# Moving the rounding of expert weights around the exponentials in an attention and mixture-of-experts kernel

## Chip, cores and metric

The kernel runs on all 8 cores of one Trainium2 chip. Each core works on two of the sixteen sequences, and no core waits for another. The metric is the device time in microseconds of the slowest core.

## What is computed

Each token (16 sequences of 256 tokens, 128 wide) goes through attention with relative positions and then a mixture of 8 experts, each with a layer norm behind its residual sum. All of it is float32.

```python
AC = jnp.einsum('bhid,bhjd->bhij', q + u_bias[None, :, None, :], k)
BD = jnp.einsum('bhid,hjd->bhij', q + v_bias[None, :, None, :], rp)
attn = jax.nn.softmax((AC + _rel_shift(BD)) * scale, axis=-1)      # 16 heads of 8
x = _layernorm(x + jnp.einsum('bhij,bhjd->bhid', attn, v))
gate_scores = jax.nn.softmax(x @ Wg + bg, axis=-1)                 # the 2 best of 8 are kept
h = jax.nn.relu(jnp.einsum('bnd,edf->ebnf', x, W1) + b1)           # 8 experts, 128 -> 512
eo = jnp.einsum('ebnf,efd->ebnd', h, W2) + b2                      # 512 -> 128
x = _layernorm(x + top_2_of(gate_scores) * eo)
```

## The kernel before, in words

**Two stages.** The attention runs in 16 score steps (STEPS), each for 64 query rows of 4 heads and both sequences; every 4 steps (PART_STEPS) make a part, and every 2 steps (SCORE_STEPS) share one set of key rows and relative rows. Behind them comes the expert stage, 64 chunks (ALL_CHUNKS): 8 experts of 4 chunks for each half of the tokens. The order on each engine is written out by hand, and semaphores tie the engines together.

**One score step s.** TensorE multiplies keys by key rows (`content`, L403), turns the probabilities of step s-2 (`turn_probs`, L435), in every fourth step multiplies them by the values (L451), and adds the relative products (`relative`, L420). VectorE takes the row maxima (L797), ScalarE the exponentials (`take_exps`, L967). ScalarE and VectorE each copy one half of the turned probabilities to SBUF (L944 and L700). TensorE's `content(s)` waits for the exponentials of step s-2, and `turn_probs(s-2)` waits for these and for both copies of step s-3.

**Rows for coming steps.** In even steps GpSimd spreads the queries of the next set into key rows (`spread_keys`, L276), which TensorE needs two steps on, and VectorE does the same for the relative rows (L672). GpSimd's spreading in step s waits for the scores of step s-1, since it writes a buffer that these read.

**Expert weights.** Sixteen matrices (8 of W1, then 8 of W2) are split in a rounded high part and a low part, since products of fp32r operands run faster than those of f32. SyncE loads matrix k into one of 8 raw buffers (L316); for k of 8 and more it first waits for the low product of matrix k-8. ScalarE rounds it (`round_weights`, L955, a CAST of 128x512), and GpSimd subtracts high from raw (L343), a low product. `WEIGHTS_AT` says which matrices go with which step: ScalarE rounds them behind the exponentials of the step, in step 14 ahead of them; GpSimd makes their low products behind the key rows of that step. GpSimd works strictly in this order, so key rows of step s stand behind all low products of the steps before.

**The first layer norm of the first half.** In step 11 VectorE adds the residual (`add_residual`, L740) and takes the moments (L719, L723). ScalarE takes the first root (`take_root(1)`, L976) at the end of its step 11, which needs another activation table; the exponentials of step 12 then need theirs back. In step 12 VectorE normalises (`normalise`, L731, x_sb) behind its relative rows, TensorE turns x_sb at the end of step 13 (L470), ScalarE rounds it (L980), VectorE splits it (L746, L747), and the gates follow.

Of the kernel before, what the change touches and what calls it, by code (L numbers as in the profile page):

```python
# [7 lines left out]
F32 = mybir.dt.float32  # L8
F32R = mybir.dt.float32r
ALU = mybir.AluOpType  # L10
# [39 lines left out]
STEPS = PARTS * PART_STEPS  # L50
# [18 lines left out]
RAW = 8  # L69
# [3 lines left out]
def attention_moe_kernel(nc, w_tok, wT, queries_in, table_in, later_in, small_in, bg, W1, W2, out):  # L73
    with ExitStack() as whole:
        def sem(name):
            return whole.enter_context(nc.semaphore(name))

        def alloc(name, shape, dt=F32, stack=whole):
            return stack.enter_context(nc.sbuf_tensor(name, shape, dt))
# [22 lines left out]
        raw = alloc("raw", [P, RAW, F])  # L102
# [95 lines left out]
        w_high = sem("w_high")  # L198
        w_low = sem("w_low")
# [37 lines left out]
        def scores_at(s):  # L237
# [5 lines left out]

        TABLE_COPIES_STEP = 0, 10, 15, 18, 21, 24

        WEIGHTS_AT = {2: (0,), 4: (1,), 5: (2,), 6: (3,), 7: (4, 5), 8: (6,), 9: (7, 8), 10: (9,), 11: (10, 11),
                      12: (12,), 13: (13, 14), 14: (15,)}

        def tables_until(sg):
            return 1 + sg * TABLE_COPIES  # L250
# [8 lines left out]
        def weight_parts(k):  # L259
            e = k % E  # L260
            return (w1h, w1l) if k < E else (w2h, w2l), e
# [10 lines left out]
        def spread_keys(engine, rows, first, end):  # L272

            n, q = end - first, rows // SG * P
            src = q_key[:, rows % SG, q + first:q + end].bitcast(F32)
            return engine.tensor_tensor(key_rows[:, rows % 2, first:end],  # L276
                                        src.unsqueeze(2).to_broadcast([P, n, SH, NB]),
                                        key_mask.unsqueeze(1).to_broadcast([P, n, SH, NB]), ALU.mult)
# [9 lines left out]
        def by_dve(n):  # L288
            return n % LOW_BY_DVE == 1
# [6 lines left out]
        def low_part(engine, n):  # L296
            return engine.tensor_tensor(h_low[:, n % HBUF, :], h_full[:, n % FBUF, :],  # L297
                                        h_high[:, n % HBUF, :].bitcast(F32), ALU.subtract)

        with nc.Block() as block:  # L300
            @block.sync
            def _(sp):
                sp.dma_start(first_in[:], queries_in).then_inc(first_loaded, 16)
                sp.dma_start(table_sb[:], table_in).then_inc(table_loaded, 16)
                sp.dma_start(wtok_sb[:], w_tok.rearrange("t p d -> p t d")).then_inc(wtok_loaded, 16)
                sp.dma_start(small[:], small_in).then_inc(more_loaded, 16)
                sp.dma_start(bg_sb[:], bg.partition_broadcast(P)).then_inc(more_loaded, 16)
                for k in range(2 * E):
                    slot = k % RAW
                    if k >= RAW:  # L310

                        sp.wait_ge(w_low, k - RAW + 1)
                    e = k % E
                    src = W1[e] if k < E else W2[e].rearrange("(c p) d -> p c d", p=P)
                    dst = raw[:, slot, :] if k < E else raw[:, slot, :].rearrange("p (c d) -> p c d", c=FC)
                    sp.dma_start(dst, src).then_inc(raw_loaded[slot], 16)  # L316
                for half in range(PASSES):
                    tiles = slice(half * NB, (half + 1) * NB)
                    sp.wait_ge(out_ready, half + 1)
                    sp.dma_start(out[tiles].rearrange("t p d -> p t d"), out_sb[:, tiles]).then_inc(out_stored, 16)  # L320
                sp.wait_ge(out_stored, 16 * PASSES)

            @block.gpsimd
            def _(pool):
                nc.gpsimd.memset(eps[:], EPS).then_inc(eps_set, 1)
                nc.gpsimd.memset(table[:, 1:], 0.0).then_inc(table_zeroed, 1)
                nc.gpsimd.memset(values[:], 0.0).then_inc(values_zeroed, 1)
                pool.wait_ge(values_zeroed, 1)
                nc.gpsimd.memset(values[:, :, :, DH:DH + 1], 1.0).then_inc(values_ones, 1)


                for s in range(STEPS - 1):
                    rows = s // SCORE_STEPS + 1
                    if s % SCORE_STEPS == 0 and s < STEPS - SCORE_STEPS:

                        pool.wait_ge(q_low, min(rows, SG - 1) + 2)
                        if s:
                            pool.wait_ge(scores_done, s)
                        spread_keys(nc.gpsimd, rows, 0, P).then_inc(key_rows_made, 1)
                    for k in WEIGHTS_AT.get(s, ()):  # L340
                        pool.wait_ge(w_high, k + 1)
                        (high, low), e = weight_parts(k)
                        nc.gpsimd.tensor_tensor(low[:, e, :], raw[:, k % RAW, :], high[:, e, :].bitcast(F32),  # L343
                                                ALU.subtract).then_inc(w_low, 1)


                for n in range(ALL_CHUNKS):
                    if not by_dve(n):
                        pool.wait_ge(h_high_done, n + 1)
                        low_part(nc.gpsimd, n).then_inc(low_by_pool, 1)  # L350
# [546 lines left out]
            def _(act):  # L897
# [6 lines left out]
                def high_queries(sg, i0, i1):  # L904
                    act.wait_ge(q_done, sg + 1)
                    src = ps[:, Q_BANK[sg], :].rearrange("p (b i) -> p b i", b=NB)[:, :, i0:i1]
                    nc.scalar.activation(q_key[:, sg, i0:i1].rearrange("p i b -> p b i"), src, ACT.Identity,
                                         bias=bias[:, 0, sg:sg + 1], scale=1.0).then_inc(q_high, 1)
# [30 lines left out]
                def copy_turned(e):  # L939
                    act.wait_ge(turned, e + 1)  # L940
                    if e >= PART_STEPS and e % PART_STEPS == 0:

                        act.wait_ge(pv_done, e // PART_STEPS)
                    nc.scalar.copy(probs_view(e, 0), turned_view(0)).then_inc(copied[0], 1)  # L944

                def copy_heads(part):
                    act.wait_ge(pv_done, part + 1)
                    if part:
                        act.wait_ge(o_turned, part)
                    nc.scalar.copy(o_sb[:].rearrange("p q i -> p (q i)"), ps[:, O_BANK, :]).then_inc(o_copied, 1)  # L950

                def round_weights(k):
                    act.wait_ge(raw_loaded[k % RAW], 16 * (k // RAW + 1))
                    (high, _), e = weight_parts(k)
                    nc.scalar.copy(high[:, e, :], raw[:, k % RAW, :]).then_inc(w_high, 1)  # L955
# [22 lines left out]
                def round_tokens(half):  # L978
                    act.wait_ge(x_turned, half + 1)
                    nc.scalar.copy(xh[:, half, :], ps[:, XT_BANK, 0:PTOK]).then_inc(x_high, 1)  # L980
# [6 lines left out]
                for s in range(STEPS - 1):  # L987
                    if s >= LAG_T:
                        copy_turned(s - LAG_T)
                    if s >= LAG_T + PART_STEPS and (s - LAG_T) % PART_STEPS == 0:  # L990
                        copy_heads((s - LAG_T) // PART_STEPS - 1)
                    if s == 0:
                        high_queries(1, 0, L)
                        for sg in range(2, SG):
                            high_keys(sg)
                    if s in (1, 3):
                        high_queries(2 + s // 2, 0, L)
                    if s == PART_STEPS + 1:
                        act.wait_ge(v_done, 1)
                        act.wait_ge(values_ones, 1)  # L1000
                        nc.scalar.copy(values[:, :, :, 0:DH],
                                       ps[:, V_BANK, :].rearrange("p (t h d) -> p t h d", t=TILES, h=H)).then_inc(
                                           v_copied, 1)
                    if s == STEPS - 2:
                        for k in WEIGHTS_AT[s]:
                            round_weights(k)
                    take_exps(s)
                    if s == LAST_PART + 2:
                        gate_exps(0)
                    if s < len(TABLE_COPIES_STEP) - 2:  # L1010
                        copy_tables(s + 1)
                    if s < STEPS - 2:
                        for k in WEIGHTS_AT.get(s, ()):
                            round_weights(k)
                    if s == LAST_PART - 1:
                        take_root(1)
                    if s == LAST_PART + 1:
                        round_tokens(0)
# [96 lines left out]
```

## Time and profile before

| | us |
|---|---|
| median of 3 runs | 164.65 |
| lowest and highest | 149.66, 165.05 |
| the profiled execution | 149.81 |
| its span on the slowest core (core 1) | 148.0 |
| spans of the eight cores | 147.0 to 148.0 |
| TensorE busy | 137.9 (93%) |
| VectorE busy | 108.9 (74%) |
| ScalarE busy | 99.0 (67%) |
| GpSimd busy | 75.7 (51%) |
| mean granted TensorE clock, core 1 | 0.986 |

The span runs from the first to the last instruction of a core; the profiled execution's own time holds a little more around it. A busy time counts what an engine executes, not what it waits for, and matmuls overlap, so that the start of one group to the start of the next says more than a group's own duration. In a timeline each line is one instruction or a few alike: start, time, engine, line, operation, output and input, count. Brackets give the idle time ahead of it and what ended that.

### The profile page before, as it was taken

How to read it: one execution, taken by the hardware profiler on the slowest of the kernel's cores; microseconds unless marked ns; L12 is line 12 of the kernel's file. 1: busy time of each engine (PE TensorE's matmuls, PEld its weight loads, DVE VectorE, ACT ScalarE, POOL GpSimd, SP SyncE). 2: the span in 40 equal slices, each digit the busy share in tenths (PEclk: the TensorE clock that was granted, in tenths of full speed). 3: DMA queues.
4: the chain of work that ended last, by engine and by line, in shares of the span. 5: the costliest groups of instructions: out<-in, count | busy, mean ns of one | idle time of the engine just before them, and what ended most of it. 6: DMA issues, size and time to landing. Idle time of an engine off the chain costs nothing.

```text
span 148.0 us, 5069 instructions; the slowest of 8 cores (147.0 to 148.0 us)
## 1 busy us (share of the span) xinstructions
PE 137.9 (93%) x2088; PEld 121.3 (82%) x2088; DVE 108.9 (74%) x252; ACT 99.0 (67%) x229; POOL 75.7 (51%) x79
## 2 busy tenths in 40 slices
PE   7999999999999979998899999999999998999940
PEld 7465779688888969897799898999989987999920
DVE  0097988675275670777947799998988999999952
ACT  4178987966746667469966595688769665786510
POOL 8100540443353795736839016466876456866720
PEclk9999999999999999999999999999999999999995
DMA  4897000020220242200000000000000000001001
GB/s 143 192 276 259 22 0 4 9 69 0 75 75 27 66 124 75 78 0 4 0 4 4 0 0 4 9 0 0 2 4 0 0 0 0 4 0 40 0 0 35
DMA packets 7335, 5.95 MB, mean 40 GB/s; under 512 B 656, under 2 KB 6032, under 8 KB 7312
## 3 DMA queue, kind: packets, MB, share of 16 engines
q1 hardware_dynamic: 7024, 5.24, 12.2%
q10 hardware_dynamic: 288, 0.39, 1.1%
q8 instruction: 16, 0.26, 0.8%
q14 instruction: 7, 0.06, 0.1%
HBM read 5.37 MB, written 0.26 MB: 38 GB/s over the span
## 4 chain that ended last, share of the span: by engine, by line
PE 63%; DVE 18%; issue 9%; POOL 4%; ACT 3%; DVEq 0%; ACTq 0%
PE ps L420 17%; PE ps L403 10%; PE ps L435 8%; DVE h_high L849 6%; PE ps L451 5%; DVE x_sb L861 4%; PE ps L359 3%; PE ps L488 3%; PE ps L583 2%; PE ps L584 2%; PE ps L585 2%; PE ps L600 2%; POOL key_rows L276 2%; PE ps L597 2%; PE ps L598 2%
## 5 line engine op out<-in xcount | busy, mean ns | idle before, releaser
L297 POOL TENSOR_TENSOR h_low<-h_full,h_high 128x256 fp32r<-128x256 f32 x48 | 35.8, 765 | 24.3 <-DVE h_high L849 24.3
L1041 ACT ACTIVATE h_full<-ps,small 128x256 f32<-128x256 f32 x64 | 29.1, 477 | 13.7 <-PE ps L585 9.7
L967 ACT ACTIVATE probs<-ps,neg_max 128x256 f32<-128x256 f32 x64 | 25.1, 477 | 15.9 <-DVE neg_max L797 15.9
L420 PE MATMUL ps<-table,rel_rows 128*32 128x194 f32 (+59 forms) x1024 | 31.9, 275 | 0.0
L420 PEld LDWEIGHTS ps<-table,rel_rows 128*32 128x32 f32 x1024 | 24.9, 110 | 5.8 <-issue 1.8
L797 DVE TENSOR_REDUCE neg_max<-ps 128x4 f32<-128x1024 f32 x15 | 18.3, 1223 | 10.8 <-PE ps L420 10.7
L276 POOL TENSOR_TENSOR key_rows<-q_key,first_in 128x1024 fp32r<-128x1024 f32 x7 | 16.2, 2314 | 15.1 <-DVE q_key L655 15.1
L849 DVE CAST h_high<-h_full 128x256 fp32r<-128x256 f32 x64 | 21.3, 359 | 2.0 <-ACT h_full L1041 1.7
L403 PE MATMUL ps<-keys,key_rows 128*128 128x256 f32 x128 | 19.4, 294 | 0.8 <-POOL key_rows L276 0.8
L403 PEld LDWEIGHTS ps<-keys,key_rows 128*128 128x128 f32 x128 | 16.3, 189 | 4.1 <-issue 3.8
L343 POOL TENSOR_TENSOR w1l<-raw,w1h 128x512 fp32r<-128x512 f32 x8 | 10.2, 1281 | 18.3 <-ACT w1h L955 18.3
L583 PE MATMUL ps<-xh,w1h 128*128 128x256 f32 x64 | 19.2, 301 | 0.0
L597 PE MATMUL ps<-h_high,w2h 128*128 128x256 f32 x64 | 18.5, 289 | 0.0
L600 PE MATMUL ps<-h_low,w2h 128*128 128x256 f32 x64 | 18.2, 284 | 0.3 <-POOL h_low L297 0.3
L585 PE MATMUL ps<-xh,w1l 128*128 128x256 f32 x64 | 18.0, 282 | 0.0
L584 PE MATMUL ps<-xl,w1h 128*128 128x256 f32 x64 | 18.0, 281 | 0.0
L598 PE MATMUL ps<-h_high,w2l 128*128 128x256 f32 x64 | 17.9, 280 | 0.0
L700 DVE COPY probsT<-ps 128x512 f32<-128x512 f32 x17 | 11.5, 683 | 8.2 <-PE ps L451 6.4
L435 PE MATMUL ps<-later,probs 128*128 128x128 f32 x128 | 16.6, 273 | 0.6 <-issue 0.6
L435 PEld LDWEIGHTS ps<-later,probs 128*128 128x128 f32 x128 | 14.3, 141 | 1.0 <-issue 0.8
L343 POOL TENSOR_TENSOR w2l<-raw,w2h 128x512 fp32r<-128x512 f32 x8 | 10.1, 1285 | 7.7 <-ACT w2h L955 7.7
L600 PEld LDWEIGHTS ps<-h_low,w2h 128*128 128x128 f32 x64 | 12.1, 188 | 0.6 <-POOL h_low L297 0.5
(91 smaller groups left out, 237.2 us busy)
## 6 DMA issues: line engine op xcount, KB each, us to landing
raw<-W_dram SPq DMA_DIRECT2D x16, 256.0 KB, 6.1
table_sb<-table_in_dram SPq DMA_DIRECT2D x1, 320.5 KB, 6.5
wT_sb<-wT_dram ACTq DMA_DIRECT2D x1, 256.0 KB, 3.4
wtok_sb<-w_tok_dram SPq DMA_DIRECT2D x1, 256.0 KB, 7.8
out_dram<-out_sb SPq DMA_DIRECT2D x2, 128.0 KB, 2.1
first_in<-queries_in_dram SPq DMA_DIRECT2D x1, 152.0 KB, 3.2
later<-later_in_dram ACTq DMA_DIRECT2D x1, 128.0 KB, 6.8
small<-small_in_dram SPq DMA_DIRECT2D x1, 28.0 KB, 5.5
```

The source lines that it names most:

```text
L297: return engine.tensor_tensor(h_low[:, n % HBUF, :], h_full[:, n % FBUF, :], h_high[:, n % HBUF, :].bitcast(F32), ALU.subtract)
L403: nc.tensor.matmul(ps[:, bank, cols], rows.rearrange("p i h b -> p (i h b)"), keys[:, sg, k, :], start=k == 0 and t % 2 == 0, stop=False)
L420: last = nc.tensor.matmul(ps[g * STRIP:g * STRIP + n * SR, bank, cols.start + j0:cols.start + j1], lhs, table[:, sg, window:window + j1 - ...
L435: last = nc.tensor.transpose(ps[:, T_BANK + jh, t * P:(t + 1) * P], probs[:, e % 2, t, jh * P:(jh + 1) * P], ident)
L583: nc.tensor.matmul(o, w1h[:, e, part], xh[:, half, :], start=True, stop=False)
L584: nc.tensor.matmul(o, w1h[:, e, part], xl[:, half, :], start=False, stop=False)
L585: nc.tensor.matmul(o, w1l[:, e, part], xh[:, half, :], start=False, stop=True).then_inc(h_done, 1)
L597: nc.tensor.matmul(o, high, h_high[:, m % HBUF, :], start=c == 0, stop=False)
L600: nc.tensor.matmul(o, high, h_low[:, m % HBUF, :], start=False, stop=c == FC - 1).then_inc(h_used, 1)
L849: nc.vector.tensor_copy(h_high[:, n % HBUF, :], h_full[:, n % FBUF, :]).then_inc(h_high_done, 1)
L967: last = nc.scalar.activation(probs[:, s % 2, t, :], ps[:, bank, cols], ACT.Exp, bias=neg_max[:, s % 2, t:t + 1], scale=1.0)
L1041: nc.scalar.activation(h_full[:, n % FBUF, :], ps[:, h_bank(n), 0:PTOK], ACT.Relu, bias=b1_sb[:, n % CHUNKS:n % CHUNKS + 1], scale=1.0).th ...
```

## The change

The one table `WEIGHTS_AT`, up to two matrices for a step, is replaced by two tables with at most one each: `AHEAD_OF_EXPS` for roundings in front of the step's exponentials, and `BEHIND_EXPS` for those behind them. Steps 7, 9, 11, 13 and 14 have one ahead alone, steps 4, 6, 8 and 10 have one on either side, and steps 2, 5 and 12 one behind. GpSimd makes the low products in the same order, ahead before behind, at the same place behind its key rows. Most matrices are rounded a step earlier than before (4 in step 6 in place of 7, 10 in step 10 in place of 11); no step has two behind its exponentials, and none stands between the exponentials of step 11 and the root.

```diff
-        WEIGHTS_AT = {2: (0,), 4: (1,), 5: (2,), 6: (3,), 7: (4, 5), 8: (6,), 9: (7, 8), 10: (9,), 11: (10, 11),
-                      12: (12,), 13: (13, 14), 14: (15,)}
+        AHEAD_OF_EXPS = {4: 1, 6: 4, 7: 6, 8: 7, 9: 9, 10: 10, 11: 12, 13: 14, 14: 15}
+        BEHIND_EXPS = {2: 0, 4: 2, 5: 3, 6: 5, 8: 8, 10: 11, 12: 13}
@@ GpSimd, in step s, behind spread_keys
-                    for k in WEIGHTS_AT.get(s, ()):
-                        pool.wait_ge(w_high, k + 1)
-                        (high, low), e = weight_parts(k)
-                        nc.gpsimd.tensor_tensor(low[:, e, :], raw[:, k % RAW, :], high[:, e, :].bitcast(F32),
-                                                ALU.subtract).then_inc(w_low, 1)
+                    for weights in AHEAD_OF_EXPS, BEHIND_EXPS:
+                        if s in weights:
+                            k = weights[s]
+                            pool.wait_ge(w_high, k + 1)
+                            (high, low), e = weight_parts(k)
+                            nc.gpsimd.tensor_tensor(low[:, e, :], raw[:, k % RAW, :], high[:, e, :].bitcast(F32),
+                                                    ALU.subtract).then_inc(w_low, 1)
@@ ScalarE, in step s
-                    if s == STEPS - 2:
-                        for k in WEIGHTS_AT[s]:
-                            round_weights(k)
+                    if s in AHEAD_OF_EXPS:
+                        round_weights(AHEAD_OF_EXPS[s])
                     take_exps(s)
                     if s == LAST_PART + 2:
                         gate_exps(0)
                     if s < len(TABLE_COPIES_STEP) - 2:
                         copy_tables(s + 1)
-                    if s < STEPS - 2:
-                        for k in WEIGHTS_AT.get(s, ()):
-                            round_weights(k)
+                    if s in BEHIND_EXPS:
+                        round_weights(BEHIND_EXPS[s])
```

## Rows read from the trace of the kernel before

**Rows 1.** Busy times by stretch, the expert stage: engine busy (instructions), PE clock, DMA

```profile
84.00:141.00 57.00, 55.16 (x515) 53.42 (x507) 53.34 (x164) 40.08 (x92) 35.24 (x48) 1.00 0.01 4
```

**Rows 2.** Timeline of TensorE, steps 9 to 13

```profile
51.91 2.02 PE L420 MATMUL ps<-table,rel_rows 128*32 128x196 f32 x64
54.76 1.19 PE L403 MATMUL ps<-keys,key_rows 128*128 128x256 f32 x8 [0.82 <-POOL key_rows L276]
...
60.40 1.22 PE L403 MATMUL ps<-keys,key_rows 128*128 128x256 f32 x8
...
62.42 2.03 PE L420 MATMUL ps<-table,rel_rows 128*32 128x196 f32 x64
64.38 0.66 PE L463 MATMUL ps<-later,o_sb 128*128 128x128 f32 x4
...
68.69 1.22 PE L403 MATMUL ps<-keys,key_rows 128*128 128x256 f32 x8
70.55 1.06 PE L435 MATMUL ps<-later,probs 128*128 128x128 f32 x8 [0.65 <-issue]
71.55 2.02 PE L420 MATMUL ps<-table,rel_rows 128*32 128x196 f32 x64
73.82 0.44 PE L470 MATMUL ps<-later,x_sb 128*128 128x128 f32 x2 [0.25 <-DVE x_sb L731]
```

**Rows 3.** Timeline of GpSimd, steps 7 to 12

```profile
49.12 2.52 POOL L343 TENSOR_TENSOR w1l<-raw,w1h 128x512 fp32r<-128x512 f32 x2 [2.63 <-ACT w1h L955]
51.60 3.01 POOL L276 TENSOR_TENSOR key_rows<-q_key,first_in 128x1024 fp32r<-128x1024 f32 x1
...
63.95 1.27 POOL L343 TENSOR_TENSOR w2l<-raw,w2h 128x512 fp32r<-128x512 f32 x1 [2.02 <-ACT w2h L955]
...
70.41 3.01 POOL L276 TENSOR_TENSOR key_rows<-q_key,first_in 128x1024 fp32r<-128x1024 f32 x1
```

**Rows 4.** Timeline of ScalarE, steps 4, 11 and 12, and the third root

```profile
32.53 1.57 ACT L967 ACTIVATE probs<-ps,neg_max 128x256 f32<-128x256 f32 x4 [1.19 <-DVE neg_max L797]
...
67.22 1.15 ACT L955 CAST w2h<-raw 128x512 fp32r<-128x512 f32 x2
68.39 1.28 ACT L976 ACT_TABLE_LOAD   x1
...
69.89 0.56 ACT L944 COPY probsT<-ps 128x512 f32<-128x512 f32 x1
...
71.77 1.57 ACT L967 ACTIVATE probs<-ps,neg_max 128x256 f32<-128x256 f32 x4
...
129.28 1.28 ACT L976 ACT_TABLE_LOAD   x1
130.97 0.29 ACT L976 ACTIVATE root<-mv,eps 128x2 f32<-128x2 f32 x1 [0.41 <-DVE mv L723]
```

**Rows 5.** Timeline of VectorE, steps 6 to 12, and the last layer norm

```profile
42.94 1.22 DVE L672 TENSOR_TENSOR rel_rows<-q_rel,first_in 128x1024 f32<-128x1024 f32 x1
...
45.71 1.23 DVE L797 TENSOR_REDUCE neg_max<-ps 128x4 f32<-128x1024 f32 x1 [0.95 <-PE ps L420]
...
51.17 1.56 DVE L672 TENSOR_TENSOR rel_rows<-q_rel,first_in 128x1024 f32<-128x1024 f32 x1
...
66.34 0.42 DVE L740 TENSOR_TENSOR attn<-attn,wtok_sb 128x256 f32<-128x256 f32 x1
...
67.42 0.66 DVE L700 COPY probsT<-ps 128x512 f32<-128x512 f32 x1
...
69.97 1.57 DVE L672 TENSOR_TENSOR rel_rows<-q_rel,first_in 128x1024 f32<-128x1024 f32 x1
...
71.64 2.12 DVE L731 TENSOR_SCALAR x_sb<-attn,mv,rstd 128x128 f32<-128x128 f32 x2
...
144.85 0.60 DVE L731 TENSOR_SCALAR out_sb<-x_sb,mv,rstd 128x128 f32<-128x128 f32 x2
```

**Rows 6.** DMA issues of the page: size, median us from issue to landing

```profile
raw<-W_dram SPq DMA_DIRECT2D x16, 256.0 KB, 6.1
```

## The prediction

> **What bounds the kernel now.** I read the granted clock and busy shares by stretch first. In the expert stage, 84 to 141 us, TensorE is busy 55.16 of 57 us at full granted clock [rows 1]: the stage runs at its matmul stream, and whatever brings its start forward brings the end forward. The change touches nothing there. So the question is how long TensorE stands still in the sixteen score steps, 20 to 84 us. TensorE's timeline [rows 2] shows the pattern: content products, then eight transposes, then relative products. In step 11 the first two take 62.42 - 60.40 = 2.02 us from start to start, and the third takes 64.38 - 62.42 = 1.96. Against this pattern three places are late:
>
> (a) Step 10's content products start at 54.76, where 51.91 + 1.96 = 53.87 was possible: 0.89 late, idle time ended by GpSimd's key rows.
> (b) In step 13 content and transposes take 71.55 - 68.69 = 2.86 in place of 2.02: 0.84 late, at the transposes (70.55).
> (c) The transposes of x_sb start at 73.82, where 71.55 + 1.96 = 73.51 was possible: 0.31 late, ended by VectorE's x_sb.
>
> Together 2.04 us from start to start; the three idle times that the rows print add up to 0.82 + 0.65 + 0.25 = 1.72. All three lead back to where weights are rounded.
>
> (a) The key rows for step 10 are GpSimd's product at 51.60 [rows 3]. They wait in GpSimd's order behind the low products of weights 4 and 5, whose high parts ScalarE makes behind the exponentials of step 7, so that the pair starts only at 49.12.
> (b) ScalarE rounds weights 10 and 11 at 67.22 for 1.15 us, and only then come the table load (68.39, 1.28), the root, and the copy of turned probabilities at 69.89, ending 70.45 [rows 4]. That copy is one that step 13's transposes wait for; they start at 70.55.
> (c) VectorE's relative rows start at 69.97 and take 1.57, against 1.22 in step 6; GpSimd's key rows behind them take 3.01; and x_sb, issued at 71.64, takes 2.12 where the same form takes 0.60 at the end of the kernel [rows 3, 5]. Its end comes after GpSimd's end, 70.41 + 3.01 = 73.42. So one engine's operation stands while the other's runs.
>
> **The change, part by part.** The sixteen roundings and sixteen low products stay; no instruction, DMA or byte is added. Only places change.
>
> Eight more roundings are put ahead of exponentials (steps 4, 6 to 11, 13; step 14 had its one). A pair of casts takes 67.22 to about 68.37, so each is some 0.5 us from start to start and 0.65 in full. ScalarE's idle time in front of the exponentials, waiting for VectorE's maxima, is 1.19 us in step 4 [rows 4], the least of these steps. I cost these eight at 0, because this wait hides them. Without the cover each would cost at most 0.65. Their data: the raw loads take 6.1 us at the median [rows 6]; those of weights 8 to 15 are released by the low products of weights 0 to 7, and all of these come at their old time or earlier, a step or more ahead of need. SyncE's queue holds nothing else until the output. 0.
>
> (a) Weights 4 and 5 are now rounded around step 6's exponentials and 6 ahead of step 7's. Step 7's exponentials ended shortly before 48.4, so weight 6's high part is there by about 46.5. Its low product takes half of 51.60 - 49.12 = 2.48, that is 1.24, and ends near 47.8. The key rows then run from 47.8 to 50.8 even at the long 3.01, against a need at 53.87. Gain 0.89. I looked for what is late next: step 10 also waits for the exponentials of step 8, relative rows started at 51.17 [rows 5], and copies of step 7, and none reaches 53.87.
>
> Even-step low products can now meet VectorE's relative rows (steps 4, 6, 8, 10). The row of 51.17 shows what such a meeting costs VectorE: 1.56 - 1.22 = 0.34; the longest would be a whole product, 1.28. In step 6 I expect about 1.0: the low product of weight 4 follows key rows and lies where relative rows start. The relative rows are for a step two further on, and what they push back, the copy and the next maxima, has cover: before the maxima of 45.71 VectorE stands idle for 0.95 [rows 5]. So 0, at worst 1.28 - 0.95 = 0.3.
>
> (b) With 10 and 11 gone from behind step 11's exponentials, the table load can start at 67.22 in place of 68.39, as far as the moments are done: they follow the residual sum of 66.34 by 1.08 us (it is followed by the copy at 67.42) [rows 5]. At the third root the load of 129.28 ends 0.41 us before the root starts [rows 4]: loads are issued ahead of that wait. So the root and the copy come 1.17 us earlier, the copy ends at 69.28, and content products end at about 68.69 + 1.05. The stall of 0.84 goes.
>
> (c) GpSimd's low products now end earlier: 11's follows step 10's exponentials, as 9's did at 63.95, 12's follows at 65.19, and key rows at 66.43 instead of 70.41, ending before 69.5. Relative rows at 69.97 then run free (1.22), and x_sb takes 0.6 from about 71.3: ready at 71.9, against TensorE's need at 73.51 - 0.84 = 72.67. The stall of 0.31 goes. Weight 13's product follows step 12's exponentials, as 12's did, so it starts after x_sb. (These times are on the old axis; from step 10 on all are 0.89 earlier.)
>
> Step 14's content products wait for the exponentials of step 12. Those start at 71.77 now, 1.32 behind the copy's end, with their table load between; with the copy 1.17 earlier they may start at 70.60 and end at 72.1, ahead of need (72.7). No new stall.
>
> Sum: 2.04 by the starts, 1.72 by the idle times. I take 1.9, nearer the starts, since those are what the next products follow. Profiled execution: 149.81 us, of which 148.0 are the span. 149.81 - 1.9 = **147.9 us**. The median of the three runs shown, 164.65, lies 9.9% above; 149.66, the lowest, is the execution this sum speaks of. In share the gain is 1.3%.
>
> **Where a rule speaks against this.** The sum in (c) leaves a close meeting. VectorE's residual sum starts at 66.34. GpSimd, on the same axis, would start its key rows at 66.43, directly behind weight 12's low product. The operand ports show in the rows as taken in turn: x_sb stood until the key rows were done [rows 3, 5]. If VectorE asks first it goes first and GpSimd is delayed by 0.4 us, which costs nothing. At 51.17 and 69.97 VectorE was already waiting when a product ended, and went before the next. If GpSimd is first, the sum stands for the key rows' own time, about 1.9: the 3.01 of 70.41 less the 71.54 - 70.41 = 1.13 in which relative rows still ran. The margin is 0.09 us.
> The Trainium skill (SBUF — State Buffer, Who interferes with whom) says that a VectorE instruction with two SBUF inputs and a GpSimd one reading SBUF hold a shared port pair exclusively, and that issue order decides who blocks. The trace agrees: 2.12 for 0.60.
>
> **The rivals.**
> *R1, the port is lost.* The key rows get in front of the residual sum. The moments end at 67.42 + 2.0 = 69.4; with the table load ahead of the wait, the root starts there, and the copy ends 0.76 later, at about 70.25, 0.2 before the old 70.45. So (b) brings only 0.2; VectorE's maxima, relative rows and x_sb also come some 1.2 later than in the forecast, x_sb at about 73.2 against a need of 73.3, so (a) and (c) stay. Gain 0.89 + 0.2 + 0.3 = 1.4: 148.4 us. For it: the margin. Against: VectorE won twice.
> *R2, only (a) goes.* Something else holds step 13, such as VectorE's copy or the maxima, or the expert stage gives part back: gain 0.9, 148.9 us. For it: a wait for several semaphores is named after one. Against: ScalarE's copy ends 0.1 before the transposes.
> *R3, no gain.* The stalls at the key rows only move to an exponential or a copy: 149.8. Against: the slack above.
> *R4, a late root (slower).* As R1, but the key rows stretch to the long 3.01 and the load sits behind the moments. Then the moments end at 67.42 + 3.0 = 70.4, the root starts at 71.7, the copy ends at 72.5, and the reloaded exponentials start at 72.5 + 1.3 = 73.8 and end at 75.4. Step 14, which started soon after 73.82 + 0.2, starts at 75.4: 1.4 late on the old axis, and 0.89 is still gained at (a): 150.3 us. It decides once the root starts 1.6 us later than its old 69.67: its start plus 0.78, 1.32 and 1.57 then passes 74.0 + 0.89. Against: the load of 129.28.
>
> **How the numbers follow.** Forecast 0.52, R1 0.24, R2 0.12, R3 0.07, R4 0.05. The forecast's own range is 147.5 to 148.3. Both bounds of the sum, R1 and R2 are within 147.1 to 149.3; below lies only an expert stage that itself shortens, by up to 0.7; R3 and R4 are left out. No case reaches 2% (3 us), about what a measurement of this kernel can tell from no change: faster 0.07 for an expert stage that falls into better step, within 0.90, slower 0.03.
>
> **What would show it.** (a) Key rows that start near 48 us and no idle time ahead of step 10's content products. (b) No cast between step 11's exponentials and the table load, and transposes of step 13 about 1.05 us behind their content products. (c) x_sb at 0.6 us in place of 2.12. The port: a residual sum of 0.42 us (forecast) or over 2 us (R1). It is wrong if TensorE's stretches from 20 to 84 us show a new idle time, if exponentials start late behind a cast, or if the expert stage takes longer than before.

## The result and the profile after

Against the kernel before, the comparable runs give a ratio of 0.9886, with a 95% interval of 0.9858 to 0.9914: 1.3 to 2.1 us of 149.8. The profiled execution took 147.57 us in place of 149.81, its longest core 145.7 in place of 148.0, and the medians of the eight spans are 145.6 and 147.65, 2.05 apart. Forecast: 1.9 us, and with it a ratio of 0.987. The gain is clear of no change, and below 2%. (Some executions of every kernel here take about 164 us; only the others, called comparable, are used, and so the plain median of the six runs, 148.22, says little.)

First the expert stage, 57 us long as in [rows 1], in the busy times by stretch (stretch, length, then busy time of TensorE, its weight loads, VectorE, ScalarE and GpSimd with the number of instructions, granted clock, DMA):

```profile
82.00:139.00 57.00, 55.15 (x504) 53.44 (x505) 53.12 (x163) 40.15 (x92) 35.50 (x48) 1.00 0.01 4
```

TensorE is busy for 55.15 us, against 55.16 before. The stage is as dense as it was and only starts earlier. Lines of the kernel after are 2 higher than before from L343 (now L345) to ScalarE's root (L976, now L978), and the same at L276, L297 and L1041.

The timeline of the kernel after, TensorE in steps 9 to 13, answers [rows 2]:

```profile
51.66 2.02 PE L422 MATMUL ps<-table,rel_rows 128*32 128x196 f32 x64
53.60 1.22 PE L405 MATMUL ps<-keys,key_rows 128*128 128x256 f32 x8
...
67.57 1.21 PE L405 MATMUL ps<-keys,key_rows 128*128 128x256 f32 x8
68.63 1.06 PE L437 MATMUL ps<-later,probs 128*128 128x128 f32 x8
69.62 2.02 PE L422 MATMUL ps<-table,rel_rows 128*32 128x196 f32 x64
71.57 0.44 PE L472 MATMUL ps<-later,x_sb 128*128 128x128 f32 x2
```

No bracket is left. From step 9's relative products to step 10's content products are 53.60 - 51.66 = 1.94 us, where the kernel before took 2.85. Step 13 takes 69.62 - 67.57 = 2.05 for content and transposes (2.86), and the transposes of x_sb follow 1.95 behind the relative products (2.27). That is 0.91 + 0.81 + 0.32 = 2.04 us.

The timeline of the other engines in the kernel after, GpSimd, ScalarE and VectorE, answers [rows 3 to 5]:

```profile
44.96 2.54 POOL L345 TENSOR_TENSOR w1l<-raw,w1h 128x512 fp32r<-128x512 f32 x2 [1.24 <-ACT w1h L957]
47.45 2.04 POOL L276 TENSOR_TENSOR key_rows<-q_key,first_in 128x1024 fp32r<-128x1024 f32 x1
...
65.32 2.22 POOL L276 TENSOR_TENSOR key_rows<-q_key,first_in 128x1024 fp32r<-128x1024 f32 x1
...
32.27 1.57 ACT L969 ACTIVATE probs<-ps,neg_max 128x256 f32<-128x256 f32 x4 [0.65 <-DVE neg_max L799]
...
66.46 1.28 ACT L978 ACT_TABLE_LOAD   x1 [0.23 <-DVE mv L725]
...
67.96 0.57 ACT L946 COPY probsT<-ps 128x512 f32<-128x512 f32 x1
...
42.69 2.12 DVE L674 TENSOR_TENSOR rel_rows<-q_rel,first_in 128x1024 f32<-128x1024 f32 x1
...
45.45 1.23 DVE L799 TENSOR_REDUCE neg_max<-ps 128x4 f32<-128x1024 f32 x1
...
65.22 0.42 DVE L742 TENSOR_TENSOR attn<-attn,wtok_sb 128x256 f32<-128x256 f32 x1
...
68.85 1.22 DVE L674 TENSOR_TENSOR rel_rows<-q_rel,first_in 128x1024 f32<-128x1024 f32 x1
...
70.18 0.60 DVE L733 TENSOR_SCALAR x_sb<-attn,mv,rstd 128x128 f32<-128x128 f32 x2
```

The reader is to see four things. The key rows of step 8 start at 47.45 and are done four microseconds ahead of TensorE. Those of step 12 start at 65.32, 0.10 behind VectorE's residual sum (65.22), and take 2.22 in place of 2.04: VectorE won the close meeting, and it did so on all eight cores of this execution, each time by 0.08 to 0.10 us. x_sb takes 0.60 in place of 2.12. And the table load of the first root has a wait in its bracket: it started only when the moments were done, 0.23 us after ScalarE was free. That last one contradicts a step of the prediction.

### The profile page after: what moved, and what is told of

Read it like the earlier page. It is cut to its first block, busy times and chain, and to the rows that moved or that the text cites. A ratio compares the mean times of both kernels' runs of the same rounds, so it can differ in the third digit from the quotient of the medians.

```text
span 145.7 us, 5069 instructions; the slowest of 8 cores (144.9 to 145.7 us)
## 1 busy us (share of the span) xinstructions
PE 137.3 (94%) x2088; PEld 121.4 (83%) x2088; DVE 108.1 (74%) x252; ACT 99.3 (68%) x229; POOL 74.0 (51%) x79
## 4 chain that ended last, share of the span: by engine, by line
PE 72%; DVE 15%; issue 7%; ACT 2%; POOL 1%; DVEq 1%; ACTq 0%
PE ps L422 21%; PE ps L405 12%; PE ps L437 10%; DVE h_high L851 6%; PE ps L453 5%; DVE x_sb L863 4%; PE ps L361 3%; PE ps L490 3%; PE ps L585 2%; PE ps L587 2%; PE ps L586 2%; PE ps L602 2%; PE ps L599 2%; PE ps L600 2%; PE ps L465 1%
## 5 line engine op out<-in xcount | busy, mean ns | idle before, releaser
L297 POOL TENSOR_TENSOR h_low<-h_full,h_high 128x256 fp32r<-128x256 f32 x48 | 35.8, 766 | 24.7 <-DVE h_high L851 24.7
L1041 ACT ACTIVATE h_full<-ps,small 128x256 f32<-128x256 f32 x64 | 29.1, 478 | 13.6 <-PE ps L587 9.5
L276 POOL TENSOR_TENSOR key_rows<-q_key,first_in 128x1024 fp32r<-128x1024 f32 x7 | 14.4, 2057 | 14.7 <-DVE q_key L657 14.7
L345 POOL TENSOR_TENSOR w2l<-raw,w2h 128x512 fp32r<-128x512 f32 x8 | 10.2, 1287 | 13.8 <-ACT w2h L957 13.8
L345 POOL TENSOR_TENSOR w1l<-raw,w1h 128x512 fp32r<-128x512 f32 x8 | 10.2, 1287 | 11.6 <-ACT w1h L957 11.6
```

What stands on the lines that cost most here:

```text
L1041: nc.scalar.activation(h_full[:, n % FBUF, :], ps[:, h_bank(n), 0:PTOK], ACT.Relu, bias=b1_sb[:, n % CHUNKS:n % CHUNKS + 1], scale=1.0).th ...
```

## The experiments

Ratios are to the kernel before; "after" has 0.989. A bracket with "issue" is idle time in which the profile shows nothing that the engine waited for.

### Stall (a) alone

```diff
-        ... 6: (3,), 7: (4, 5), ...
+        ... 6: (3, 4), 7: (5,), ...
```

> The kernel before with weight 4 rounded behind the exponentials of step 6 in place of step 7; nothing else moved. My theory: only stall (a) goes, the content products of step 10 start 0.89 us earlier, while the transposes of step 13 still start about 1.85 us behind their content products (before: 70.55 - 68.69 = 1.86) and x_sb still takes about 2.1 us. Execution 0.89 us shorter than before, ratio 0.994. Rival, the three gains are not independent (what is gained at step 10 is lost at step 13): no gain, ratio 1.000. Rival, (a) carries the whole change: ratio 0.989.

Measured: ratio 0.9931 (0.9905 to 0.9956). The timeline of this kernel, GpSimd and TensorE:

```profile
50.19 2.02 POOL L276 TENSOR_TENSOR key_rows<-q_key,first_in 128x1024 fp32r<-128x1024 f32 x1
...
69.52 1.06 PE L435 MATMUL ps<-later,probs 128*128 128x128 f32 x8 [0.65 <-issue]
...
72.78 0.44 PE L470 MATMUL ps<-later,x_sb 128*128 128x128 f32 x2 [0.24 <-DVE x_sb L731]
```

One weight moved by one step takes the key rows out of TensorE's way; the brackets of (b) and (c) stand as before. (a) is 0.7 to 1.4 us by the times. Both rivals fall: 1.000 and 0.989 lie outside the interval.

### Stalls (b) and (c) without (a)

```diff
-        ... 10: (9,), 11: (10, 11), 12: (12,), ...
+        ... 10: (9, 10), 11: (), 12: (11, 12), ...
```

> The kernel before with weight 10 rounded behind the exponentials of step 10 and weight 11 behind those of step 12, so that no rounding and no low product of step 11 is left; steps 2 to 9 as before. My theory: stall (a) stays (key rows of step 8 for 3.0 us, 0.82 us idle ahead of step 10), stalls (b) and (c) go: transposes of step 13 about 1.06 us behind their content products, x_sb 0.6 us. Execution 0.84 + 0.31 = 1.15 us shorter than before, ratio 0.992. Rival (R2 of the prediction), step 13 is held by something else: ratio 1.000 to 0.998.

Measured: 0.9941 (0.9911 to 0.9971), 0.9 us in place of 1.15; the interval, 0.4 to 1.3 us, holds both, so only the trace tells what is missing. Timeline of this kernel, TensorE in steps 13 and 14, and ScalarE:

```profile
68.83 1.22 PE L403 MATMUL ps<-keys,key_rows 128*128 128x256 f32 x8
69.88 1.06 PE L435 MATMUL ps<-later,probs 128*128 128x128 f32 x8
...
73.02 1.19 PE L403 MATMUL ps<-keys,key_rows 128*128 128x256 f32 x8
74.28 1.07 PE L435 MATMUL ps<-later,probs 128*128 128x128 f32 x8
...
73.57 0.61 ACT L944 COPY probsT<-ps 128x512 f32<-128x512 f32 x1
```

Both stalls are gone. But content and transposes of step 14 lie 74.28 - 73.02 = 1.26 apart in place of 1.05: the two casts that I had put behind step 12's exponentials push the copy to 73.57, and the transposes start 0.10 behind its end. 1.15 less this 0.21 is 0.94. Two casts behind the reloaded exponentials are not free; after the change only one stands there.

### (b) put back on ScalarE alone

```diff
+        spare = alloc("spare", [P, 3, F], F32R)
...
                     take_exps(s)
+                    if s == LAST_PART - 1:
+                        for i in range(2):
+                            nc.scalar.copy(spare[:, i, :], raw[:, 12 % RAW, :])
```

> The kernel after, with two more casts of 128x512 on ScalarE between the exponentials of step 11 and the first root, into a spare tile that nobody reads; GpSimd and VectorE as after. My theory: ScalarE's own order makes stall (b): table load 0.8 us later (two casts of 0.51 each, less the 0.23 us that the load waited for the moments), transposes of step 13 start about 0.8 us late, x_sb still 0.6 us. Execution 0.8 us longer than after (ratio to before 0.994). Rival, (b) came from VectorE or GpSimd: equal to after, ratio 0.989.

(`LAST_PART - 1` is step 11.) Measured: 0.9920 (0.9892 to 0.9948), some 0.5 us over after. Timeline:

```profile
66.33 1.15 ACT L1012 CAST spare<-raw 128x512 fp32r<-128x512 f32 x2
67.49 1.28 ACT L979 ACT_TABLE_LOAD   x1
...
69.65 1.06 PE L438 MATMUL ps<-later,probs 128*128 128x128 f32 x8 [0.64 <-issue]
...
70.40 0.60 DVE L734 TENSOR_SCALAR x_sb<-attn,mv,rstd 128x128 f32<-128x128 f32 x2
```

The bracket of (b) is back at its old size, and x_sb stays at 0.60. So ScalarE's order ahead of the root is the cause of (b), and not of (c). By starts TensorE is 0.80 late, as expected; the ratio's interval includes that.

### (c) put back on GpSimd alone

```diff
+        spare = alloc("spare", [P, 3, F], F32R)
...
+                        for i in range(3 if s == STEPS - 4 else 0):
+                            nc.gpsimd.tensor_tensor(spare[:, i, :], raw[:, 12 % RAW, :],
+                                                    w2h[:, 12 - E, :].bitcast(F32), ALU.subtract)
                         pool.wait_ge(q_low, min(rows, SG - 1) + 2)
```

> The kernel after, with three more low products on GpSimd (into a spare tile that nobody reads) ahead of the key rows of step 12, so that these start near 69.0 us as they did relative to VectorE's relative rows in the kernel before; ScalarE as after. My theory: key rows take about 3.0 us, relative rows of step 12 some 1.3 to 1.6, x_sb about 2 us in place of 0.60, and TensorE stands 0.7 to 0.8 us ahead of the transposes of x_sb: execution about 0.8 us longer than after (ratio to before 0.994). Rival, VectorE was late for the root and not for GpSimd: x_sb stays at 0.6 us and the execution equals after, 0.989.

(`STEPS - 4` is step 12.) Measured: 1.0089 (1.0052 to 1.0126), 3 us over after, almost four times the 0.8 expected. x_sb is late by the key rows, as expected; but TensorE's idle time is 1.96 us in place of 0.7 to 0.8, and a lower clock follows it. Timeline of this kernel, GpSimd, VectorE and TensorE:

```profile
69.45 3.01 POOL L277 TENSOR_TENSOR key_rows<-q_key,first_in 128x1024 fp32r<-128x1024 f32 x1
72.42 2.52 POOL L349 TENSOR_TENSOR w2l<-raw,w2h 128x512 fp32r<-128x512 f32 x2
...
69.08 1.50 DVE L678 TENSOR_TENSOR rel_rows<-q_rel,first_in 128x1024 f32<-128x1024 f32 x1
...
73.83 0.44 PE L476 MATMUL ps<-later,x_sb 128*128 128x128 f32 x2 [1.96 <-DVE x_sb L737]
...
75.05 1.80 PE L441 MATMUL ps<-later,probs 128*128 128x128 f32 x8
```

The two instructions of x_sb by themselves, from the view of that tile (shortest, median and longest in ns):

```profile
L737 DVE TENSOR_SCALAR x_sb<-attn,mv,rstd x2: 1302/1580/1857, 70.7 to 72.5; 128x128 f32<-128x128 f32 x2
```

The first stands for the key rows (1.86). The second is issued at 72.5, just behind GpSimd's next product (72.42), and stands for that too (1.30 in place of 0.34). That makes 1.96 us of idle time. And the busy times by stretch show what came behind it (the granted clock is the number after GpSimd's; 1.00 stands for 2.4 GHz, 0.50 for 1.2):

```profile
75.00:76.00 1.00, 1.00 (x7) 1.00 (x7) 0.50 (x1) 0.47 (x2) 0.00 (x0) 0.58 0.06 16
76.00:77.00 1.00, 1.00 (x9) 0.65 (x12) 0.00 (x0) 1.00 (x5) 0.00 (x0) 0.50 0.00 0
```

The granted clock fell from 2.4 to 1.2 GHz until some point between 78 and 79 us. This happened on five of eight cores, with spans of 148.9 to 149.3; on cores 1, 4 and 7, with the same idle time of 1.95 or 1.96, it stayed up, and their spans are 146.9 to 147.8. A core on which it fell has a mean granted clock of 0.978 to 0.982. The kernel's two other comparable runs have one such core and three, and not the same ones.

### Late key rows with nothing queued behind them

The three spare products stay, and beside them:

```diff
-        AHEAD_OF_EXPS = {..., 11: 12, 13: 14, 14: 15}
-        BEHIND_EXPS = {..., 10: 11, 12: 13}
+        AHEAD_OF_EXPS = {..., 11: 12, 14: 14}
+        BEHIND_EXPS = {..., 10: 11, 13: 13, 14: 15}
```

> The kernel with late key rows (three more products ahead of those of step 12), with weight 13 rounded behind the exponentials of step 13 in place of 12, 14 ahead of those of step 14 and 15 behind them, so that no low product is queued behind the late key rows. My theory: the first x_sb instruction still stands for the key rows (1.86 us), the second takes 0.34 in place of 1.30, TensorE's idle time ahead of the transposes of x_sb falls from 1.96 to about 1.0, and the granted clock stays up: execution about 1.0 us longer than after, ratio 0.995 to 0.996. Rival, the fall of the clock does not hang on the idle time: ratio over 1.003.

Measured: 0.9996 (0.9975 to 1.0018), 1.6 us over after in place of 1.0. The view of x_sb and, in a second fence, the timeline of TensorE on the longest core:

```profile
L737 DVE TENSOR_SCALAR x_sb<-attn,mv,rstd x2: 334/1093/1852, 72.3 to 74.0; 128x128 f32<-128x128 f32 x2
```

```profile
74.44 0.44 PE L476 MATMUL ps<-later,x_sb 128*128 128x128 f32 x2 [0.98 <-DVE x_sb L737]
...
88.74 1.07 PE L441 MATMUL ps<-later,probs 128*128 128x128 f32 x8 [0.68 <-DVE probsT L706]
```

What was asked is answered: 1.85 and 0.33 us, 0.98 us idle, and the granted clock stays up on all cores, in this execution and in the eight other comparable ones (no mean under 0.985). The rest is a stall of my own making, ahead of the transposes at 88.74: weight 15 is now rounded behind step 14's exponentials, and its low product (GpSimd, 83.93, 1.28 us) lies over a small instruction of VectorE's gates (84.27), which takes 0.97 us, where the same one took 0.17 in the kernel above. VectorE's maxima and the copy that these transposes wait for come late by that. The rival, over 1.003, falls.

### Key rows ahead of weight 12's low product

```diff
 (GpSimd)
-                        if s in weights:
-                            k = weights[s]
+                        for k in (() if s == 11 else (12, 13) if s == 12 and weights is BEHIND_EXPS else
+                                  (weights[s],) if s in weights else ()):
```

> The kernel after, with only GpSimd's order changed: weight 12's low product goes behind the key rows of step 12. My theory: the key rows start 1.25 us earlier, near 64.1, and hold the port when VectorE's residual sum comes at 65.2, until about 66.0: sum about 1.2 us in place of 0.42, table load 0.7 us later, transposes of step 13 some 0.6 us late: ratio to before 0.993. Rival: earlier key rows do no harm: 0.989.

Measured: no ratio, since it has a single comparable time, 148.69 us. Timeline, GpSimd, VectorE, ScalarE and TensorE:

```profile
64.73 2.02 POOL L276 TENSOR_TENSOR key_rows<-q_key,first_in 128x1024 fp32r<-128x1024 f32 x1
...
65.88 1.15 DVE L742 TENSOR_TENSOR attn<-attn,wtok_sb 128x256 f32<-128x256 f32 x1
...
67.84 1.28 ACT L978 ACT_TABLE_LOAD   x1 [0.95 <-DVE mv L725]
...
70.01 1.06 PE L437 MATMUL ps<-later,probs 128*128 128x128 f32 x8 [0.56 <-issue]
```

The sum takes 1.15 (1.2 expected), the load waits 0.72 longer (0.7), and step 13's transposes are 0.7 late (0.6). By the trace, key rows that come earlier do harm when they come into the sum's time; one time cannot confirm the ratio.

### The port lost by a tenth of a microsecond

```diff
+                    if half == 0:
+                        nc.vector.memset(out_sb[:], 0.0)
                     dve.wait_ge(wtok_loaded, 16)
```

> The kernel after, with one memset of VectorE (out_sb, 128x512, overwritten later by the result) in front of the first residual sum, so that the sum asks for its operands a few tenths of a microsecond behind the start of GpSimd's key rows instead of 0.10 ahead. My theory: the key rows hold the port, the residual sum takes over 1.7 us in place of 0.42, and, as the profile after has the first root's table load behind the moments, the whole delay of 1.7 to 2.1 us reaches the transposes of step 13: execution about 2.0 us longer than after, ratio to before 1.002. The prediction's R1, which had the load ahead of the moments: about 0.6 us longer, 0.993. Rival, no port: the memset's own 0.3 us, of which the 0.1 us of slack hides a part: 0.990.

It did not test what it was made for. Its profiled execution took 148.47 us, its only comparable time. Timeline, VectorE and GpSimd:

```profile
66.13 0.48 DVE L741 MEMSET out_sb<- 128x512 f32 x1
66.54 0.36 DVE L744 TENSOR_TENSOR attn<-attn,wtok_sb 128x256 f32<-128x256 f32 x1
...
66.26 2.52 POOL L276 TENSOR_TENSOR key_rows<-q_key,first_in 128x1024 fp32r<-128x1024 f32 x1
```

The memset came 0.13 ahead of the key rows, and these took 0.49 more than their 2.03, the time until the sum too was nearly done. I read this as the memset keeping the port and the sum following it in; all eight cores show the same, but no run tests it. The version with an early load on top (the line shown further below) measured 0.9890 (0.9852 to 0.9928), and says nothing of a lost port either, for the same reason; its expectation:

> As the kernel with the memset, and ScalarE takes a root of one column into a scratch tile ahead of its wait for the moments, so that the table load is done before them. My theory: the residual sum still takes over 1.7 us, the load lies beside it, and 1.3 us of the 2.0 come back: execution 0.6 to 0.7 us longer than after, ratio to before 0.993, the figure of R1. Rival, the delay reaches TensorE by VectorE's copy and maxima and not by the root: as without the early load, 1.002.

So the delay was made with instructions that leave GpSimd alone (its key rows take 2.03 us beside them):

```diff
+        spare_stats = alloc("spare_stats", [P, 2, 6])
...
                     dve.wait_ge(wtok_loaded, 16)
+                    if half == 0:
+                        for i in range(2):
+                            nc.vector.bn_stats(spare_stats[:, i, :], wtok_sb[:, i, :])
```

> The kernel after, with two moments instructions of VectorE (bn_stats of the residual tokens into a scratch tile) in front of the first residual sum in place of the memset, which had itself kept GpSimd's key rows waiting. The moments ran beside GpSimd's products at 0.49 us in the expert stage of the kernel before, so they should not hold the port. My theory: the key rows (65.3) start before the sum asks (65.6), the sum takes about 1.9 us in place of 0.42, table load about 2.2 us later, step 13's transposes about 2.1 us late: ratio to before at least 1.002, and up to 1.013 if the granted clock falls behind the idle time as it did on five of eight cores with late key rows. Rival, VectorE gets the port whenever both want it: the sum at 0.42 us, delay 0.35, ratio 0.990.

Measured: 1.0088 (1.0052 to 1.0123). Timeline, VectorE, ScalarE, GpSimd and TensorE:

```profile
65.92 2.20 DVE L746 TENSOR_TENSOR attn<-attn,wtok_sb 128x256 f32<-128x256 f32 x1
...
68.94 1.28 ACT L982 ACT_TABLE_LOAD   x1 [2.21 <-DVE mv L726]
...
65.81 2.03 POOL L277 TENSOR_TENSOR key_rows<-q_key,first_in 128x1024 fp32r<-128x1024 f32 x1
...
71.10 1.51 PE L438 MATMUL ps<-later,probs 128*128 128x128 f32 x8 [1.82 <-ACT probsT L950]
```

The sum asks 0.11 us behind the key rows and takes 2.20 in place of 0.42. The load waits 2.21 us, and TensorE stands for 1.8. All eight cores have this, with a sum of 2.18 to 2.21. Behind it the granted clock fell to the lower level on cores 1, 2 and 5 (spans 148.7 to 149.6), and stayed up on the other five, whose spans, 146.9 to 148.0, are those of the kernel before. Two instructions of 0.24 us each undo the whole change.

### The lost port with the table load in front

```diff
                     if n == 1:
                         act.wait_ge(eps_set, 1)
+                        nc.scalar.activation(warm[:], eps[:], ACT.Sqrt)
                     act.wait_ge(var_ready, n)
```

> As the kernel with the two moments instructions, and ScalarE takes a root of one column ahead of its wait for the moments, so that the table load lies beside the long sum. My theory: 1.3 of the 2.1 us come back, stall ahead of step 13's transposes 0.7 to 0.8 us, no fall of the clock: ratio 0.993 to 0.994, what R1 of the prediction gave. Rival, VectorE's copy and maxima carry the delay: no gain over the kernel without the early load.

Measured: 0.9914 (0.9882 to 0.9946). Timeline, ScalarE and TensorE:

```profile
66.41 1.28 ACT L981 ACT_TABLE_LOAD   x1
...
68.55 0.29 ACT L983 ACTIVATE root<-mv,eps 128x2 f32<-128x2 f32 x1 [0.64 <-DVE mv L726]
...
69.42 1.07 PE L438 MATMUL ps<-later,probs 128*128 128x128 f32 x8 [0.47 <-ACT probsT L950]
```

The sum still takes 2.19 us. The idle time falls from 1.82 to 0.47, less than the 0.7 to 0.8 expected, and with it goes the fall of the clock (no core's mean is under 0.986 in five runs). The same line put into the kernel after, without the delay:

> The kernel after, with a root of one column ahead of ScalarE's wait for the moments. My theory: the load starts 0.23 us earlier and the copy ends 0.1 to 0.2 us earlier, but TensorE does not wait for it any more (no idle time in the profile after): same as after, ratio 0.989. Rival, the root still sets the time: 0.2 us shorter than after, 0.987.

Measured: 0.9886 (0.9807 to 0.9965), the same as after. That interval holds the rival's 0.987 too; the trace decides, with no idle time and step 13's transposes 1.06 us behind their content products in both kernels. It is insurance, and no gain.

### All roundings behind the exponentials

```diff
-        AHEAD_OF_EXPS = {4: 1, 6: 4, 7: 6, 8: 7, 9: 9, 10: 10, 11: 12, 13: 14, 14: 15}
-        BEHIND_EXPS = {2: 0, 4: 2, 5: 3, 6: 5, 8: 8, 10: 11, 12: 13}
+        AHEAD_OF_EXPS = {14: (15,)}
+        BEHIND_EXPS = {2: (0,), 4: (1, 2), 5: (3,), 6: (4, 5), 7: (6,), 8: (7, 8), 9: (9,), 10: (10, 11), 11: (12,),
+                       12: (13,), 13: (14,)}
```

> The kernel after, with the same weights per step, but all roundings of steps 2 to 13 behind the exponentials. My theory: up to step 10 nothing is lost (key rows of step 8 start about 50.1 and are done 1.5 us ahead of need); in step 11 one cast stands in front of the table load (0.51 less 0.23) and weight 12's low product starts behind step 11's exponentials, so that key rows run beside the relative rows again: step 13's transposes 0.2 us late, x_sb ready up to 0.4 us late; 0.3 to 0.6 us longer than after, ratio 0.991 to 0.993. Rival, the place ahead of the exponentials is worth nothing: 0.989. Rival, it carries most of the change: 0.996 or more.

Measured: no ratio; its comparable times, 148.01 and 149.73 us, are too few and too far apart. Timeline, GpSimd, VectorE and TensorE:

```profile
68.46 2.03 POOL L277 TENSOR_TENSOR key_rows<-q_key,first_in 128x1024 fp32r<-128x1024 f32 x1
...
69.26 2.31 DVE L674 TENSOR_TENSOR rel_rows<-q_rel,first_in 128x1024 f32<-128x1024 f32 x1
...
67.98 1.21 PE L405 MATMUL ps<-keys,key_rows 128*128 128x256 f32 x8
69.33 1.06 PE L437 MATMUL ps<-later,probs 128*128 128x128 f32 x8
```

Step 13's transposes come 1.35 behind content, 0.3 late (0.2 expected), and relative rows take 2.31, since the key rows (68.46) now lie beside them; x_sb's transposes start 0.06 late. By the trace, some 0.3 of the 2.04 us hang on the place ahead of the exponentials; the rest comes with rounding a step earlier. The times are too few to confirm that.

## Why the prediction was right, and where it was not

The trace gives back the full 2.04 us of the starts, and not the 1.72 of the idle times; 1.9 was taken between them.

**(a)** The step holds: 0.89 by the sum, 0.91 in the trace, 0.9931 alone.

**(b)** The stall went, as said (0.81 in the trace for 0.84), but by less margin. I had read from the third root that loads are issued ahead of the wait for the moments. The kernel after still has that at the third root (its load is done 0.40 us ahead of the root), but the first root's load stands behind the moments: it waits for them 0.23 us here, 0.95 and 2.21 where the sum was late. The first root has a second wait, for eps, but that alone does not explain it: the exponentials have two waits in the program as well, and their load in step 12 starts at 68.55, ahead of the end of the maxima (68.93). Why the first root's load stands where it does stays open. The copy behind the root starts 67.96 - 67.57 = 0.39 us behind step 13's content products, where it was 69.89 - 68.69 = 1.20: 0.81 earlier and not 1.17. It ends at 68.53, and the transposes start at 68.63. The forecast had 0.46 us between the two (69.28, and 68.69 + 1.05 = 69.74). That the wrong step cost nothing is luck: 0.10 us of slack were left.

**(c)** Right in mechanism and size: 0.32 for 0.31, x_sb at 0.60.

**Roundings ahead of exponentials at 0.** Right in cost: in step 4 0.65 us of idle time is left. Step 13 is tighter: of its 1.20 us before nothing is left, but its exponentials (72.98) still start 0.03 us behind the maxima, as those of step 11 do. Of the port meetings, step 6 cost VectorE 2.12 - 1.22 = 0.90 (about 1.0 forecast), the next maxima started without idle time, and TensorE did not notice.

**The close meeting.** The key rows asked 0.10 behind the sum (0.09 forecast), and VectorE went first. They paid 0.19, not 0.4.

**The rivals.** R2 and R3 fall with the two one-part kernels, whose gains (0.0069 and 0.0059) add up to after's 0.0114 within their intervals. R1 did not happen, but its price was wrong: 1.4 us of gain left, it said, whereas the lost port gives 1.0088, more than all of the gain. The failed step is again "with the table load ahead of the wait": the moments end, and the load's 1.28 us still follow. With the load put there, 0.9914 was measured, and R1's 148.4 us is 0.991. The other part of the difference, the granted clock, stood in no case. R4 had the load behind the moments, as it is, and key rows of 3.01. With key rows of 2.03 the cores whose clock stays up are as long as before; what makes that kernel slower than before is the clock.

**The rule of the Trainium skill** (SBUF — State Buffer, Who interferes with whom) is that a VectorE instruction with two SBUF inputs and a GpSimd one that reads SBUF exclude each other, and whoever issues first goes first. The sums, which have two such inputs, agree: 0.42 us when 0.10 ahead, 2.20 and 1.15 when behind. (The 2.12 for 0.60 that the prediction set beside the rule is of x_sb, which reads one tile and two columns.) In the memset's kernel, as I read it, a GpSimd instruction that was already waiting was passed by VectorE's next one.

## What to carry to other kernels

Fill the idle time in front of an engine's wait, not the path behind it: by the traces, nine casts ahead of the exponentials cost nothing here, and two ahead of the root cost 0.8 us. When a transfer or product of one engine is moved earlier, look at what it now lies beside on a shared port, and how many tenths decide who is first; an order that holds by 0.1 us is not safe against the next small edit. And do not read the place of a table load from another call of the same helper: the calls can have other waits, and the loads other places.

## What was not expected of the hardware

The granted clock. An idle time of TensorE of 1.8 to 2.0 us was followed by 1.2 GHz for 3 to 4 us on five of eight cores in one profiled execution and on three of eight in another, with the same idle time on the cores where it stayed at 2.4. By the mean clocks of all comparable runs of these two kernels, it fell 20 times in 64 (8 cores, 8 runs). It was not seen behind idle times of 0.98, 0.82 and less. Where it fell, a stall of 2 us cost 3 to 4. Why some cores keep the clock is left open.

The port. GpSimd's next queued product, started 0.1 us ahead of VectorE's second x_sb instruction, cost it 0.96 us more; so a pair of short instructions can stand twice. And weight 15's product cost a 0.17 us instruction of the gates 0.80 more.
